# Softmax probabilities transposed by DMA on the SyncE queue instead of on TensorE

**Profiler page.** One profiled execution on the slowest core, in us unless ns is written; L12 is line 12 of the kernel. 1 busy time (PEld: TensorE's weight loads), 2 busy tenths in 40 slices (PEclk: granted clock), 3 DMA queues, 4 the chain that ended last, 5 costly groups with the idle time before them and its releaser, 6 DMA issues.

```text
span 1895.1 us, 28205 instructions; the slowest of 8 cores (1889.2 to 1895.1 us)
## 1 busy us (share of the span) xinstructions
PE 1798.1 (95%) x9921; PEld 916.7 (48%) x10112; DVE 1047.4 (55%) x1920; ACT 371.7 (20%) x737; POOL 132.1 (7%) x194
## 2 busy tenths in 40 slices
PE   2865899999999999999999999999999999999998
PEld 2543345554555445545545455445555444444444
DVE  3442436655566674676675655676566444534425
ACT  2432022222322113311213132112222000000000
POOL 1006100000000000000000000000000000000000
PEclk9988899999999999999999999999999999999999
DMA  9460643433334315324443333324434344344334
GB/s 249 109 156 23 113 79 55 79 56 68 59 54 79 67 34 96 61 40 73 81 74 58 68 57 62 72 40 73 79 56 78 56 89 74 71 79 78 56 67 178
DMA packets 27782, 146.62 MB, mean 77 GB/s; under 512 B 3200, under 2 KB 3328, under 8 KB 21760
## 3 DMA queue, kind: packets, MB, share of 16 engines
q0 software_dynamic: 23760, 118.50, 35.9%
q1 hardware_dynamic: 3600, 26.22, 4.0%
q10 hardware_dynamic: 288, 0.10, 0.0%
HBM read 254.90 MB, written 8.39 MB: 139 GB/s over the span
## 4 chain that ended last, share of the span: by engine, by line
PE 92%; DMA 2%; POOL 2%; issue 1%; DVE 1%; ACT 1%; DVEq 0%; SPq 0%; ACTq 0%; POOLq 0%
PE ring L390 51%; PE ring L457 29%; PE turn L420 3%; PE score L406 3%; PE avps L432 3%; POOL y_sb L330 2%; DMA probsT<-x_oth 1%; DMA qaT<-wkv_l 1%; PE score L409 1%; PE score L371 1%; DVE ln_st L589 1%; DMA y_sb<-x_own 1%; PE score L377 1%; ACT probs L493 0%; PE turn L358 0%
## 5 line engine op out<-in xcount | busy, mean ns | idle before, releaser
L390 PE MATMUL ring<-xnT,gu_ring 128*128 128x512 bf16 x4469 | 1012.0, 379 | 7.2 <-DVE qaT L602 0.2
L390 PEld LDWEIGHTS ring<-xnT,gu_ring 128*128 128x128 bf16 x4608 | 445.1, 98 | 496.2 <-issue 0.5
L672 DVE TENSOR_TENSOR y_sb<-y_sb,ring 128x512 f32<-128x512 f32 x640 | 436.0, 687 | 130.0 <-PE ring L457 101.1
L457 PE MATMUL ring<-wd_sb,hact 128*128 128x512 bf16 x2012 | 445.5, 381 | 25.8 <-DVE y_sb L672 23.9
L457 PEld LDWEIGHTS ring<-wd_sb,hact 128*128 128x128 bf16 x2048 | 200.7, 98 | 267.6 <-issue 28.0
L535 ACT ACTIVATE probs<-score,stats 128x1024 bf16<-128x1024 f32 (+2 forms) x192 | 171.8, 895 | 640.3 <-DVE stats L626 639.4
L626 DVE TENSOR_REDUCE stats<-score 128x1 f32<-128x1024 f32 (+3 forms) x128 | 131.1, 1024 | 290.6 <-PE score L409 157.1
L516 ACT ACTIVATE gated<-ring 128x512 f32<-128x512 f32 x128 | 76.4, 597 | 511.2 <-PE ring L390 507.0
L618 DVE SCALAR_TENSOR_TENSOR hact<-gated,ring 128x512 bf16<-128x512 f32 x128 | 87.3, 682 | 128.9 <-PE ring L390 128.9
L614 DVE SCALAR_TENSOR_TENSOR gated<-gated,ring 128x512 f32<-128x512 f32 x128 | 87.1, 681 | 125.3 <-ACT gated L516 125.2
L457 PE MATMUL ring<-wd_sb,qaT 128*128 128x512 bf16 x502 | 110.6, 379 | 0.5
(11 more groups left out here) (51 smaller groups left out, 582.0 us busy)
## 6 DMA issues: line engine op xcount, KB each, us to landing
gu_ring<-wg_l POOLq DMA_DIRECT2D x64, 512.0 KB, 5.1
gu_ring<-wu_l POOLq DMA_DIRECT2D x64, 512.0 KB, 5.1
wd_sb<-wd_l POOLq DMA_DIRECT2D x16, 2048.0 KB, 15.1
y_sb<-x_own SPq DMA_DIRECT2D x8, 1024.0 KB, 21.5
probsT<-x_oth SPq DMA_DIRECT2D x8, 1024.0 KB, 7.5
gu_ring<-wq_l POOLq DMA_DIRECT2D x16, 512.0 KB, 5.1
wd_sb<-wo_l POOLq DMA_DIRECT2D x4, 2048.0 KB, 15.7
y<-y_sb SPq DMA_DIRECT2D x8, 1024.0 KB, 3.9
```

The lines of the kernel that those rows point to most:

```text
L390: mm = E.matmul(out, w[:, dc * 128:(dc + 1) * 128], xnT[:, dc * 1024 + th * 512: dc * 1024 + (th + 1) * 512], start=(dc == 0), stop=(dc == ...
L457: mm = E.matmul(out, lhs, wd_sb[:, i * 2048 + es * 512: i * 2048 + (es + 1) * 512], start=(i == 0), stop=(i == 3))
L672: E.tensor_add(ysl, ysl, ring[k % N_RING]).then_inc(v_ring, 1)
```

**Starting point.**

| what | before |
|---|---|
| time, median of 3 runs | 1897.26 us (lowest 1896.98) |
| the profiled execution's own time | 1896.66 us |
| its span in the trace (slowest core) | 1895.1 us; all cores 1889.2 to 1895.1 |
| mean granted TensorE clock by core | 0.987 to 0.989 |
| TensorE matmul busy | 1798.1 us (95%) |
| VectorE busy | 1047.4 us (55%) |
| ScalarE busy | 371.7 us (20%) |
| chain that ended last | TensorE 92%, DMA 2%, GpSimd 2% |
| in that chain: gate, up and query groups (L390) / down and output projection (L457) | 51% / 29% |
| in that chain: probability transposes (L420) | 3% |
| moved by DMA | 146.62 MB, 77 GB/s on the mean |

**Computes.**

```python
xn   = layernorm(x)
q    = (xn @ Wq).reshape(B, T, 16, 128);  k = xn @ Wk;  v = xn @ Wv
attn = softmax(where(causal, q @ k.T / sqrt(128), -inf))
a    = (attn @ v).reshape(B, T, 2048) @ Wo + bo
f    = (silu(xn @ w_gate.T) * (xn @ w_up.T)) @ w_down.T
out  = x + a + f
```

**Patch.** Transposes on TensorE (`turn_probs`) and the copies on VectorE (`pt_out`) are gone. In their place the SyncE program issues one DMA transpose for each sub-unit, from `probs` to `probsT`, once VectorE has scaled it and the pair two before has been multiplied. Each of the five `probs` buffers has a semaphore of its own; the attention matmuls and the exponentials that reuse a buffer wait on it. The SyncE queue had nothing to issue between the input loads at the start and the output stores at the end.

```diff
 
         first = 16 + 8
         self.score_at = {first + s.n: s for s in self.subs}
-        self.turn_at = {first + s.n + 3: s for s in self.subs}
         last_of_pair = {s.pair: s.n for s in self.subs}
         self.av_at = {first + n + 4: p for p, n in last_of_pair.items()}
-        self.last_of_pair = last_of_pair
         self.unit_end_at = {first + s.n: s for s in self.subs if s.last}
         self.pair_of = {s.pair: s for s in self.subs}
+        self.subs_of = {p: [s for s in self.subs if s.pair == p] for p in last_of_pair}
 
 
 def build_nc():
@@ -252,7 +251,11 @@
 
         p_s, v_raw, v_max, a_exp = sem("p_s"), sem("v_raw"), sem("v_max"), sem("a_exp")
         v_z, v_rec, v_f0, v_scale = sem("v_z"), sem("v_rec"), sem("v_f0"), sem("v_scale")
-        p_pt, v_pt, p_av, a_av = sem("p_pt"), sem("v_pt"), sem("p_av"), sem("a_av")
+        d_pt = [sem(f"d_pt{i}") for i in range(N_PROB)]
+        p_av, a_av = sem("p_av"), sem("a_av")
+
+        def turned(E, sub):
+            E.wait_ge(d_pt[sub.n % N_PROB], 16 * (sub.n // N_PROB + 1))
 
         def x_landed(E, t):
             if t < NT:
@@ -270,6 +273,14 @@
                 E.dma_start(out=x_tile(t), in_=x_oth_d[(t - NT) * 128:(t - NT + 1) * 128, :]).then_inc(d_oth[t % 2], 16)
                 if t == NT + 1:
                     E.dma_start(out=bo_sb[:, :], in_=bo_d).then_inc(d_bo, 16)
+            for sub in C.subs:
+                E.wait_ge(v_scale, sub.n + 1)
+                if sub.pair >= 2:
+                    E.wait_ge(p_av, sub.pair - 1)
+                n = sub.cols // 128
+                j0 = sub.key0 // 128
+                E.dma_start_transpose(out=pair_T(sub.pair)[:, j0:j0 + n, sub.hh, :],
+                                      in_=prob(sub)).then_inc(d_pt[sub.n % N_PROB], 16)
             for tt in range(NT):
                 E.wait_ge(v_ring, C.freed[C.k_tile["down", 15, tt, 3]][1])
                 E.dma_start(out=y_d[tt * 128:(tt + 1) * 128, :],
@@ -410,19 +421,9 @@
                                       start=False, stop=True)
                 mm.then_inc(p_s, 1)
 
-            def turn_probs(sub):
-                E.wait_ge(v_scale, sub.n + 1)
-                if sub.n:
-                    E.wait_ge(v_pt, sub.n)
-                else:
-                    E.wait_ge(v_xnt, 16)
-                for q8 in range(sub.cols // 128):
-                    mm = E.transpose(turn[:, q8 * 128:(q8 + 1) * 128],
-                                     prob(sub)[:, q8 * 128:(q8 + 1) * 128], id_sb[:, :])
-                mm.then_inc(p_pt, 1)
-
             def attend(pair):
-                E.wait_ge(v_pt, C.last_of_pair[pair] + 1)
+                for sub in C.subs_of[pair]:
+                    turned(E, sub)
                 if pair:
                     E.wait_ge(a_av, pair)
                 else:
@@ -436,8 +437,6 @@
             def burst(j):
                 if j in C.score_at:
                     scores(C.score_at[j])
-                if j in C.turn_at:
-                    turn_probs(C.turn_at[j])
                 if j in C.av_at:
                     attend(C.av_at[j])
 
@@ -529,7 +528,7 @@
             def exps(sub):
                 E.wait_ge(v_max, sub.n + 1)
                 if sub.n >= N_PROB:
-                    E.wait_ge(p_pt, sub.n - N_PROB + 1)
+                    turned(E, C.subs[sub.n - N_PROB])
                 if sub.c == 1:
                     E.activation(st(sub, E0), st(sub, NEGM), AF.Exp, bias=st(sub, NEGM + 1), scale=-1.0)
                 E.activation(prob(sub), score2[:, 0:sub.cols], AF.Exp,
@@ -629,15 +628,6 @@
                     E.reduce_max(st(sub, NEGX), score2[:, 0:sub.cols], axis=AX.X, negate=True).then_inc(v_raw, 1)
                     E.wait_ge(v_raw, raw[0])
                     E.tensor_tensor(negm(sub), st(sub, NEGX), st(sub, NEGM), op=ALU.min).then_inc(v_max, 1)
-
-            def pt_out(sub):
-                E.wait_ge(p_pt, sub.n + 1)
-                if sub.pair >= 2:
-                    E.wait_ge(p_av, sub.pair - 1)
-                n = sub.cols // 128
-                j0 = sub.key0 // 128
-                E.tensor_copy(pair_T(sub.pair)[:, j0:j0 + n, sub.hh, :],
-                              turn[:, 0:sub.cols].rearrange("p (jt q) -> p jt q", q=128)).then_inc(v_pt, 1)
 
             done = {"rec": 0, "z": 0}
 
@@ -700,8 +690,6 @@
                     for i in range(len(what)):
                         if j in C.score_at:
                             row_max(C.score_at[j])
-                        if j in C.turn_at:
-                            pt_out(C.turn_at[j])
                         if i:
                             after_group(j - 1)
                             if j - 1 in C.unit_end_at:
```

**After the run.** The edit saved 3.2% of the run time.

The changed kernel takes 1833.9, 1834.4 and 1844.1 us, against 1897.0 to 1898.0 us before: a ratio of 0.9684, 95% interval 0.9652 to 0.9716, about 60 us off. (The chip's cores lie on two dies, 0 to 3 on die 0 and 4 to 7 on die 1; executions in which the cores of one die were granted a lower TensorE clock are left out on both sides.) The profiled execution took 1844.12 us, its span 1842.6 us on core 2; the seven other cores ended at 1825.0 to 1831.6.

The account below looks back on a forecast made before the run. The prediction took TensorE to set the pace between 260 and 1500 us: 1897 - 95 (transposes removed) + 13 (attention matmuls waiting) gives 1815 us, range 1798 to 2060; faster by over 2% 0.52, within 2% 0.10, slower 0.38.

Parts of the forecast that it names:

- TensorE sets the pace and only its share of the old path pays: Between 260 and 1500 us TensorE is busy 1232.90 of 1240 us; the VectorE copies, 106.0 us, were off the path.
- nearly all of the 95.6 us of TensorE's busy time would come off the end: Removing 1152 TensorE transposes between score matmuls and the next projection group saves nearly all their 95.6 us of busy time.
- a transpose lands in 3 to 5 us: Landing of an added DMA transpose of up to 256 KB, estimated from a plain 512 KB transfer's 5.1 us.
- about 7 us remain for the landing: From the end of scaling (594.56) to the attention matmul: 9 us, about 7 when the TensorE transposes are gone.
- the 604 us: Expected start of the attention matmul, four slots of some 4.6 us after one piece's scores at 585.42.
- 10 to 15 us would come back as waits of the attention matmuls: For long rows, two pieces come free together and share DMA engines with weight loads; attention matmuls wait 10 to 15 us.
- The strongest way to the other side: 192 transposes on one ordered queue, 8 us each, take 1536 us for 1240; near 2190 us; slower by over 2%: 0.38.

**Why the prediction was right in direction and too large in size.**

The main cause of the measured gain is that 1152 transposes left TensorE, the engine that sets the pace, where they had taken 55 ns each, and that their replacements on the DMA engines land, but for one on one core, before anyone waits. With no transposes at all (the attention matmuls read a constant filling) the kernel takes 1833.2 us, and with the DMA transposes 1833.9 in the best execution; with the TensorE transposes kept and only the VectorE copies left out, 1897.1 us, as before the change.

- That TensorE sets the pace and only its share of the old path pays: right. Leaving out the 106.0 us of copies on VectorE moved the time by nothing that can be measured (1897.1 to 1897.2 against 1896.0 to 1897.9 us).
- That nearly all of the 95.6 us of TensorE's busy time would come off the end: this is the step that failed. The price was 1897.1 - 1833.2 = 63.9 us. The 1152 transposes came in 192 runs, and the busy time counts each run to the modelled end of its last matmul, when the next matmul has already begun: eight transposes are busy 0.61 us and delay the following work by 0.44. The Trainium skill, in "Perfetto Trace Analysis", section "Identifying the Most-Contended Engine", says that matmul busy time is not a good measure of how close a kernel is to roofline, as matmuls are pipelined. The question here is another one, what removing matmuls saves, but busy time misleads here too, with 95.6 us for a price of 63.9 us.
- That a transpose lands in 3 to 5 us: right in size, with a median of 3.8 us, but in part by luck. It was an estimate from a plain copy, by size alone, and the transposes do not move like one: their queue's engine time grew by 252 us for 37.8 MB more, 6.7 us a megabyte, against 2.9 us for the plain transfers that were all of that queue before.
- That about 7 us remain for the landing: right for the pieces that count, though read off another. The row was of the first head of a pair, and the pair's reader comes two slots later than the 604 us that were worked out for it. For the last piece of a pair the 9 us before the change do hold (on core 5, from the end of its scaling at 603.22 to its reader at 612.24). After the change the window was 7.9 us at the least. The margin is real but not wide: with the reader one slot earlier TensorE waited 22 times on the slowest core, 26.5 us in all, and the kernel took 1867.4 to 1871.7 us.
- That 10 to 15 us would come back as waits of the attention matmuls: mis-sized for the usual case. On seven of eight cores of the profiled execution there was no such wait. One core had a single stall, with a transpose that landed after 16.35 us while the DMA engines were busy 0.96 of the time or more; it cost that execution about 10 us (1844.1 against 1833.9 and 1834.4).
- The strongest way to the other side was a queue paced by transposes of 8 us each, at 2190 us. Data did move in small pieces (153,600 more packets under 512 B), but they did not pace the queue: one issue held it for 1.2 us at the median, and on core 2 it stood 628.6 + 345.8 us waiting for VectorE to scale the next piece. The share of 16 engines that it used rose from 4.0% of 1895.1 us to 17.8% of 1842.6, that is by 252 us, or 1.3 us for each of 192. The Trainium skill, in "VectorE: DVE Perf Modes", section "The three transpose paths", gives 390 ns for a 128x128 bf16 transpose on TensorE and 1309 ns by DMA. An estimate from that page, one transpose after another, would be 449 us on TensorE and 1508 us by DMA; the runs differ from both, with 63.9 us on TensorE, and 252 us of the engines' busy time for the same 1152 tiles by DMA.

The sum with measured terms: 1897.3 us before, less the 64.3 us from the start of each run of transposes to the start of what followed it, with no waits, gives 1833.0 us; the better executions took 1833.9 and 1834.4. The predicted 1815 us had a gain of 95 for 64 and a return of 13 for 0 to 10.

**What to carry to other kernels.**

Price the removal of a run of small matmuls from the start of the run to the start of what follows it on TensorE, not by its busy time: the shorter the runs, the more of the busy time is overlap (here 0.17 us of 0.61 for eight transposes, and of 0.28 for two). A DMA transpose in place of TensorE paid here because TensorE sets the pace and the reader comes later than the landing; for another kernel, compare the landing time with the gap in the timeline from the last write of the source to the reader. Moving the reader later is not a free margin where buffers and an ordered queue tie it to earlier work: here one slot more gave 1869.3 to 1878.1 us and one slot less 1867.4 to 1871.7, against 1833.9 to 1844.1.

**What the runs showed of the hardware.**

The issue of one DMA transpose holds the SyncE queue for 1.2 us at the median (1.152 us at least on core 1), so of two pieces that come free together the second is issued over 1.2 us after the first (at 362.73 and 364.11 us on core 2). The median landing was 3.8 to 4.2 us on the eight cores, but in the stretch with the DMA engines at 1.05 and 1.32 of their time one transpose took 16.35 us. Two weight loads of 512 KB were issued around it (at 359.08 and 366.96 us); that sharing the engines with weight loads caused the late landing is not shown, as no run took them away. From 372 to 390 us, which holds the stall and what followed it, the granted clock was 0.65 and then 0.76, so that work behind the stall was slower too: a group of 16 matmuls took 3.87 us in place of 3.45.
